# Windowed attention over a paged cache: values spread by transfers, half-tile steps and one unused product per half tile

## The diff under test

Values: the second turn on TensorE (L1062 to 1069), the copy out of PSUM (L906 to 909) and the 32x32 turn on VectorE are gone. In their place VectorE copies the fetched values into an order by token (`lay_v`), and SyncE spreads them to 88 partitions with eight transfers for each group of two tiles (`spread`). Keys are kept in two runs of 88 instead of one of 176 and are turned in quarters of a group, one per half tile. The output projection does one of its two products per half tile. At the end of each half tile of the main loop TensorE makes a product that nothing reads. In the set-up, the page matches (L591 to 607) go behind the keys' rotation, page loads and row stores on GpSimd are interleaved otherwise, the reading back of values waits for the second page set of keys, and the store of updated values is issued earlier in ScalarE's program.

```diff
+def spread(g, p):                                   # on SyncE
+    sp.wait_ge(v_laid, 2 * g + 2)
+    if not isinstance(g, int) or g >= 2:
+        sp.wait_ge(summed_o, 4 * g - 4)
+    for b2 in range(2):
+        for rg in range(TPS):
+            first = T * rg + PADDED * b2
+            to = 1024 * b2 + 2 * P * rg
+            sp.dma_start(VR[p][0:CH, to:to + 2 * P], V_LAID[p][first:first + SLOTS, :]).then_inc(v_spread[p][b2], 16)
...
+    with sp.Fori(1, NG // 2) as i:
+        for p in range(2):
+            spread(2 * i + p, p)
+            store(4 * i + 2 * p - 3, 1)
+            store(4 * i + 2 * p - 2, 0)
...
                 if q == 4:                                      # GpSimd, set-up; was q == 5
-                    pool.wait_ge(lhs_set, 1)
+                    pool.wait_ge(base_set, 1)
                     pool.wait_ge(kept_w, 4)
                     pool.wait_ge(tables_k, 4)
                     pool.wait_ge(tables_q, 4)
-                    pool.wait_ge(lhs_tok_set, 1)
                     get_base(ORDER[0])
+                if q == 5:
+                    pool.wait_ge(row_set, 1)
+                    pool.wait_ge(rows_filled, 16)
+                    put_rows(0, 3)
                 if q == 6:
-                    get_base(ORDER[1])
-                    get_base(ORDER[2])
+                    put_rows(3, 6)
-            for n in range(KC):
-                put_rows(n)
+            put_rows(6, 8)
+            get_base(0)
+            get_base(1)
+            put_rows(8, NT)
...
-                cols = slice(BW // 2 * half, BW // 2 * (half + 1))   # VectorE
+                cols = slice(BW // 4 * half, BW // 4 * (half + 1))
...
+            def lay_v(g, p, half):
+                dve.wait_ge(v_in[p], 16 * (g - p) + 32)
+                if not isinstance(g, int) or g >= 2:
+                    for b2 in range(2):
+                        dve.wait_ge(v_spread[p][b2], 32 * (g - p))
+                dve.tensor_copy(V_LAID[p].rearrange("p (o c g d) -> p c o g d", o=OFFS, c=2, d=HD)[:, half, :, :, :],
+                               VG[p].rearrange("p (g o d) -> p o g d", g=G, d=HD)[:, OFFS * half:OFFS * (half + 1), :, :]).then_inc(v_laid, 1)
...
-                turn_args = ((VG, VT, v_in, vt_set, g, p), (KG, KT, k_in, kt_set, g + 1, 1 - p))[b2]
-                        turn(*turn_args, c_)
+                        turn(KG, KT, k_in, kt_set, g + 1, 1 - p, 2 * b2 + c_)
+                    if not loop and 1 <= n <= 2:
+                        lay_v(n - 1, n - 1, c_)
+                    elif b2 == 1 and (loop or n + 1 < NT):
+                        lay_v(g + 1, 1 - p, c_)
...
+                if n == Q_FIRST + 2:                            # ScalarE, set-up; Q_FIRST is 3, was 5
+                    for i, j in enumerate(ORDER):
+                        act.wait_ge(laid, WR + i + 1)
+                        act.dma_start(upd[1][P * j:P * (j + 1), :], BASE[j][1]).then_inc(upd_v_stored[j], 16)
...
-                    act.wait_ge(rows_out, 16 * NT)
+                    act.wait_ge(rows_back[0][ORDER[1]], 16)
...
                     attend((m - 4) % 8)                         # TensorE, one half tile
...
-                    if m % 4 in (1, 2):
-                        pe.wait_ge(vt_set, n + 1)
-                    turn_v((m - 1) % 8)
                     turn_p(j - 2, (m - 2) % 8)
-                if m % 2 == 0 and (loop or 6 <= j):
-                    project_o(n - 3, 1 - m // 2 % 2)
+                if loop or 6 <= j:
+                    project_o(n - 3, 1 - m // 2 % 2, m % 2)
+                if loop or 8 <= j < NS:
+                    pe.matmul(PS[6][:, 0:P], ident, CST[:, 0:P], start=True, stop=True)
```

More of the change, by code:

```diff
@@ L56 @@
 CH = KEYS // 2
+OFFS = BLOCK // 2
 NW = WR * B
@@ L70, in constants @@
     p = np.arange(P)
-    key_slot, key_off = np.arange(KEYS) // BLOCK, np.arange(KEYS) % BLOCK
+    key = np.arange(KEYS)
+    key_slot, key_off = key % CH // OFFS, OFFS * (key // CH) + key % OFFS
     dist = (BLOCK * (key_slot - BACK) + key_off).astype(np.float64)
@@ L193, in build @@
         COVER_B = ARENA[:, 1792:1792 + WR * BLOCK // 2].bitcast(BF16)
-        SAME = [region(2048 + NW * i, NW) for i in range(2)]
-        SAME_W = [region(2816 + NW * i, NW) for i in range(2)]
+        SAME = [region(23040 + NW * i, NW) for i in range(2)]
+        SAME_W = [region(23808 + NW * i, NW) for i in range(2)]
         LHS = [sb(f"lhs{i}", P)[:, :] for i in range(2)]
@@ L205, in build @@
         KT = [region(12288, BW), region(4096, BW)]
-        VT = [region(14336, BW), region(6144, BW)]
+        V_LAID = [region(14336, BW), region(2048, BW)]
         PR = [region(4 * KEYS * i, 4 * KEYS).rearrange("p (u k) -> p u k", k=KEYS) for i in range(2)]
@@ L209, in build @@
         QT = [region(24576 + D * i, D) for i in range(2)]
-        VR = [region(25088 + 1024 * i, 1024) for i in range(2)]
+        VR = [region(6144, BW), region(25088, BW)]
         ON = [region(27136 + D * i, D) for i in range(2)]
@@ L226, in build @@
         O_PS = [PS[2 * c_ + 1][:, 2 * KEYS:2 * KEYS + 128] for c_ in range(2)]
-        P_PS, V_PS, Y_PS = PS[4:6], PS[6], PS[7][:, 0:D]
+        P_PS, Y_PS = PS[4:6], PS[7][:, 0:D]
         consts_in, ints_in, wkv_in, wq_in, wo_in, gain_in, l0_got, l0_kept, l0_first_in, l0_in = (sem(n) for n in (
@@ L258, in build @@
         v_in = [sem(f"v_in{i}") for i in range(2)]
[L259 to L262, removed]
+        kt_set, v_laid, q_scaled, qt_set, lower_set, mask_set, repeat_set = (sem(n) for n in (
+            "kt_set", "v_laid", "q_scaled", "qt_set", "lower_set", "mask_set", "repeat_set"))
+        scored, lowest, probs, p_turned, p_kept = (sem(n) for n in (
+            "scored", "lowest", "probs", "p_turned", "p_kept"))
+        v_spread = [[sem(f"v_spread{i}{b2}") for b2 in range(2)] for i in range(2)]
         inverted, summed_o, divided, at_set, y_done, y_set = (sem(n) for n in (
@@ L269, in build @@
         KC = len(KEY_CHUNKS)
-        KEY_STEPS = ((9, 18), (19, 25), (26, 30), (31, None))
+        KEY_STEPS = ((9, 12), (17, 20), (25, 28), (29, None))
         QC, QN = 8, NT // 8
-        Q_FIRST = 5
+        Q_FIRST = 3
         def table_parts(cos_tab, sin_tab, g0):
@@ L337, in _ @@
             sp.wait_ge(rows_out, 16 * NT)
+            sp.wait_ge(lhs_set, 1)
             for j in ORDER:
@@ L343, in _, with store @@
             out_tiles = out.rearrange("(j s) c t -> j (s c) t", s=TPS)
-            with sp.Fori(0, NG) as g:
+            def spread(g, p):
+                sp.wait_ge(v_laid, 2 * g + 2)
+                if not isinstance(g, int) or g >= 2:
+                    sp.wait_ge(summed_o, 4 * g - 4)
                 for b2 in range(2):
-                    sp.wait_ge(y_set, 2 * g + b2 + 1)
-                    sp.dma_start(out_tiles[bass.ds(2 * g + b2, 1)].rearrange("o p t -> p (o t)"),
-                                 Y[b2]).then_inc(y_sent[b2], 16)
+                    for rg in range(TPS):
+                        first = T * rg + PADDED * b2
+                        to = 1024 * b2 + 2 * P * rg
+                        sp.dma_start(VR[p][0:CH, to:to + 2 * P], V_LAID[p][first:first + SLOTS, :]).then_inc(v_spread[p][b2], 16)
+            def store(n, b2):
+                sp.wait_ge(y_set, n + 1)
+                sp.dma_start(out_tiles[bass.ds(n, 1)].rearrange("o p t -> p (o t)"), Y[b2]).then_inc(y_sent[b2], 16)
+            spread(0, 0)
+            spread(1, 1)
+            store(0, 0)
+            with sp.Fori(1, NG // 2) as i:
[3 more added lines that the diff above has]
+                    store(4 * i + 2 * p - 2, 0)
+            for n in range(NT - 3, NT):
+                store(n, n % 2)
             for b2 in range(2):
@@ L386, in get_base, with put_rows @@
                                             bounds_check=CACHE - 1, oob_is_err=False).then_inc(base_in[j], 16)
-            def put_rows(n):
-                pool.wait_ge(k_scaled, n + 1)
-                for j in range(*KEY_CHUNKS[n]):
+            def put_rows(a, b):
+                for j in range(a, b):
+                    for n in range(KC):
+                        if j == KEY_CHUNKS[n][0]:
+                            pool.wait_ge(k_scaled, n + 1)
                     pool.indirect_dma_start(new_rows, bass.IndirectOffsetOnAxis(row_idx[:, j:j + 1], 0), ROW[:, j, :], None,
@@ L398, in _ @@
                 w_diag(q)
-                if q == 5:
-                    pool.wait_ge(lhs_set, 1)
+                if q == 4:
+                    pool.wait_ge(base_set, 1)
                     pool.wait_ge(kept_w, 4)
@@ L465, in _ @@
             gather_new(1, VG, v_in, upd[1])
-            def asked(n):
-                return n // 2 + 2, (keys, values)[n % 2]
             for n in range(NT - 2):
[L473 to L483, removed]
+                g = n // 2 + 2
+                if n % 2 == 0 and g < NG:
+                    pool.wait_ge(kt_set, 2 * n + 4)
+                    gather_cache(g, *keys[:3])
```

(151 more changed lines are left out.)

6 lines of the change are left out of this document (removed).

## What the kernel has to compute

```python
x = x + einsum('bct,bcd->bdt', x, weights[conditions])       # 128 sequences, 32 tokens, 256 features
q, k, v = x @ Wq.T, x @ Wk.T, x @ Wv.T                       # 8 query heads, 4 key/value heads, head size 32
q, k = rope(rms(q, q_norm_scale)), rope(rms(k, k_norm_scale))
blk = block_tables[seq, pos // 16]
k_blocks[blk, :, pos % 16, :] = k                            # pages of 16 keys; the tokens are written into them
v_blocks[blk, :, pos % 16, :] = v
k_all, v_all = k_blocks[block_tables], v_blocks[block_tables]
allowed = (kpos <= pos) & (kpos > pos - 128)
p = softmax(where(allowed, q @ k_all.T * SCALE, -inf))
x = x + (p @ v_all) @ Wo.T
```

## Baseline

| what | before |
|---|---|
| median of 3 runs | 439.8 us |
| profiled execution: its time / its span | 434.47 us / 432.6 us |
| granted TensorE clock, mean | 0.898 |
| busy PE / DVE / ACT / POOL | 342.9 / 345.5 / 270.9 / 222.6 us |
| chain that ended last, by engine | PE 56%, DVE 16%, DMA 10%, POOL 9%, issue 7% |
| of it the eight page matches (L593, L594) | 1% and 1% |
| of it the row stores (L392) | 7% |

### Profiler output for the unedited kernel

The page is one execution under the profiler, slowest core; times in us unless marked ns, Lnnn a source line. Parts: engine busy times, 40 slices in busy tenths (PEclk is TensorE's granted clock), DMA queues, the critical chain, the costliest instruction groups (busy, mean ns, idle before and its releaser), DMA issues.

```text
span 432.6 us, 13047 instructions
## 1 busy us (share of the span) xinstructions
PE 342.9 (79%) x5032; PEld 261.8 (61%) x5032; DVE 345.5 (80%) x637; ACT 270.9 (63%) x869; POOL 222.6 (51%) x247
## 2 busy tenths in 40 slices
PE   0399989996041003599999999999999999999996
PEld 0177878875030001377777777777777777777774
DVE  3999976899225992866798999989898998989842
ACT  1357677645010120575788888888888887888882
POOL 1323388777800104544575767667575766756200
PEclk9999999999758555555999999999999999999998
DMA  5999396122599546322234342333334343342101
GB/s 172 270 428 323 114 379 240 50 78 78 156 290 354 185 175 230 124 72 70 78 105 141 101 133 85 114 126 118 118 89 132 100 128 99 104 143 68 48 25 38
DMA packets 39894, 63.61 MB, mean 147 GB/s; under 512 B 12827, under 2 KB 34235, under 8 KB 35424
## 3 DMA queue, kind: packets, MB, share of 16 engines
q0 software_dynamic: 11760, 33.16, 23.7%
q1 hardware_dynamic: 21376, 17.59, 13.0%
q10 hardware_dynamic: 6736, 12.58, 8.9%
HBM read 93.08 MB, written 21.50 MB: 265 GB/s over the span
## 4 chain that ended last, share of the span: by engine, by line
PE 56%; DVE 16%; DMA 10%; POOL 9%; issue 7%; SPq 1%; ACT 1%; POOLq 0%; DVEq 0%
PE bank L1080 16%; PE bank L1046 12%; PE bank L1058 8%; PE bank L1067 8%; PE bank L1090 8%; POOL new_rows L392 7%; DMA arena<-new_rows 5%; PE bank L1038 4%; DVE arena L697 2%; DMA arena<-in_v_blocks,ints 2%; POOL arena L384 1%; DMA arena<-updated_v,ints 1%; DMA consts<-in_consts 1%; DVE arena L594 1%; DVE arena L593 1%
## 5 line engine op out<-in xcount | busy, mean ns | idle before, releaser
L719 DVE STREAM_TRANSPOSE arena<-arena 128x1024 f32<-128x1024 f32 x64 | 120.8, 1890 | 9.5 <-DMA arena<-updated_v,ints 9.5
L896 ACT ACTIVATE arena<-bank,arena 128x176 f32<-128x176 f32 x256 | 99.7, 405 | 17.6 <-DVE arena L727 17.6
L727 DVE TENSOR_REDUCE arena<-bank 128x2 f32<-128x352 f32 x128 | 59.9, 507 | 29.6 <-PE bank L1046 29.6
L1080 PEld LDWEIGHTS bank<-arena 88*64 88x64 f32 x2048 | 67.2, 142 | 14.3 <-issue 10.8
L1080 PE MATMUL bank<-arena 88*64 88x32 f32 x2048 | 74.4, 227 | 0.8 <-DVE arena L742 0.2
L903 ACT ACTIVATE arena<-bank 88x512 f32<-88x512 f32 x128 | 69.0, 589 | 3.1 <-PE bank L1058 3.1
L440 POOL TENSOR_SCALAR arena<-consts,small 128x176 f32<-128x176 f32 x32 | 28.2, 881 | 67.9 <-PE bank L1046 67.8
L909 ACT ACTIVATE arena<-bank 88x512 f32<-88x512 f32 x64 | 38.0, 594 | 39.6 <-PE bank L1067 39.3
L1046 PE MATMUL bank<-arena 32*64 32x176 f32 x1024 | 57.2, 341 | 0.0
L896 ACT ACTIVATION_READ_ACCUMULATOR arena<-bank,arena 128x1 f32 x256 | 52.9, 207 | 0.0
L1067 PE MATMUL bank<-consts,arena 128*88 128x128 f32 x256 | 43.5, 296 | 7.8 <-DVE arena L719 7.7
(11 more groups left out here) (137 smaller groups left out, 530.2 us busy)
## 6 DMA issues: line engine op xcount, KB each, us to landing
x_res<-in_x SPq DMA_DIRECT2D x4, 1024.0 KB, 8.5
out<-arena SPq DMA_DIRECT2D x32, 128.0 KB, 1.7
arena<-new_rows SPq DMA_DIRECT2D x3, 1024.0 KB, 15.4
arena<-new_rows ACTq DMA_DIRECT2D x3, 1024.0 KB, 18.2
updated_k<-arena SPq DMA_DIRECT2D x3, 1024.0 KB, 9.8
updated_v<-arena ACTq DMA_DIRECT2D x3, 1024.0 KB, 6.1
consts<-in_consts SPq DMA_DIRECT2D x1, 885.5 KB, 5.0
l_rows<-q_rows SPq DMA_DIRECT2D x1, 512.0 KB, 3.0
```

The costliest lines, as they stand in the source:

```text
L719: dve.transpose(turned[p][:, cols].rearrange("p (g k o) -> p g o k", g=G // 2, o=BLOCK), buf[p][:, cols].rearrange("p (g o d) -> p g o d", ...
L727: ins = dve.tensor_reduce(NMAX[m][:, 2 * r:2 * r + 2], S_PS[2 * c_ + r][:, 0:2 * KEYS].rearrange("p (y k) -> p y k", k=KEYS), AX.X, ALU.min)
L896: ins = act.activation(PR[c_][:, u, :], S_PS[2 * c_ + r][:, KEYS * y:KEYS * (y + 1)], ACT.Exp, bias=NMAX[m][:, u:u + 1], scale=-1.0, accum ...
L1080: ins = pe.matmul(O_PS[c_][64 * x:64 * (x + 1), 64 * y + HD * r:64 * y + HD * (r + 1)], PT[m % 4][0:CH, at_:at_ + 64], VR[n2][0:CH, from_: ...
```

## Timing with the edit

The edit cost 34.4% of the run time.

The changed kernel takes 585.82 us (median of 4 runs, 585.06 to 587.06) against 437.19 us before (433.53 to 446.39): ratio 1.344, 95% interval 1.3307 to 1.3573. Forecast was 403 us. The profiled execution took 585.22 us, its span is 583.2 us, 150.6 us more than before.

A forecast was written before the change was run, and what follows sets the result against it. The prediction took TensorE at full clock to bound the attention loop, VectorE next. From about 437 us it took 17 us for the loop and 17 us for the set-up, giving 403 us, range 386 to 421 us.

The forecast's parts named there:

- that the loop would run at full clock: Attention loop: TensorE sets the pace, busy 79.62 of 80 us at full clock, one tile taking 7.49 us.
- a cost of 0.27 us: Main loop, TensorE: the added product of 128 columns should take about 0.27 us, 56 of them 15 us.
- The gain of the loop, 17 us: Attention loop: 36.5 us saved by the second turn, 15 us added, about 21 left; 17 counted because copies come bunched.
- The gain of the set-up, 17 us: Set-up: 8 us from the row stores' chain plus 9 us past the stores.
- 8 us for earlier row stores: Set-up: page loads and matches no longer stand ahead of the row stores, which ended at 110.73 us; 8 us.
- 9 us because scores no longer wait for values nor the store of values for queries: Set-up past row stores: first scores stop waiting for values, updated values' store for the last queries; 9 us.
- The risk that was named: Loop: eight transfers per group land late, TensorE stands over 3 us in 16 groups, 452 us; slower by over 2%: 0.06.

## Review

### Why the prediction was wrong

**The step that failed: that the loop would run at full clock.** The forecast took TensorE's times from the loop of before at 2.4 GHz and subtracted. The changed loop runs at 1.2 GHz from its first tile to its last: granted clock 0.50, 6.23 us a half tile (two sequences) instead of 3.745, and 56 x 2.485 = 139 of the 150.6 us that the span grew. TensorE did fewer products and was not waiting: from 215 to 578 us it was busy 362.94 of 363 us. The forecast let the clock fall only in gaps that late transfers leave; it stayed low without them.

**The main cause is that the change split the output projection over two half tiles, when the second turn of the values had gone too.** Before, the loop also began at the low clock; it rose to the full one at 204.7 us, near the end of the first projection, behind products over all 128 rows. With the projection of the changed kernel put back in one piece, nothing else changed, the clock came back and the time fell from 585.8 to 438.8 us (median of ten runs). With the split alone put into the kernel before, four runs took 437.6, 438.1, 533.7 and 614.5 us, at mean clocks from 0.902 down to 0.595, while the kernel before stayed between 433.5 and 457.5 us in 24 runs. With the removed turn's work put back as unused transposes, the projection still split, the clock rose only at 299.5 us and the time was 473.6 us (one run). So the split is enough to make the rise a matter of chance, and with the turn gone too it came in none of the changed kernel's four timed runs. What decides in a single execution whether the clock rises stays open; the two long runs left a time and a mean clock, but no trace, and the part of the missing turn rests on one run.

The Trainium skill, page "TensorE: Matmul & The Clock Gate", section "What's actually happening", says that throttled is the default, that activity releases it, and that there are two levels. The traces agree on the two levels (0.50 and 1.00 in every window of the loop without a change). The same section says that the clock is set by how busy TensorE has been of late. Busy time as the profile counts it was not enough here: TensorE was busy 80.00 of 80 us at 0.50.

**The unused product.** It was taken for a cost of 0.27 us; at full clock, beside half a projection, it takes 0.31. There its 128 columns did not bring the clock up in any of the changed kernel's runs; 512 columns in its place did, at once, and the kernel took 463.0 us, 123 us less with more work (one run). Behind a whole projection it has a use: without it the one run took 460.9 us instead of 438.8, the clock was lost in waits again and again, and only six of the twelve whole projections that began at the low clock brought it back; with the product it was three of three.

**The gain of the loop, 17 us, was right in kind and a little too large.** With a burst of wide products ahead of the loop (one run, 544.7 us) the clock rose, and for some 60 us, until a wait of 1.42 us, the changed loop ran at 3.50 us a half tile. Over 56 half tiles that would be 56 x 0.245 = 14 us less than before.

**The gain of the set-up, 17 us, was not there.** It was counted in two steps: 8 us for earlier row stores, and 9 us because scores no longer wait for values nor the store of values for queries. The row stores began 5.6 us earlier (58.89 instead of 64.45 us), but page loads now stand between them, and they ended at 112.79 instead of 110.73 us. The first scores never waited for values: the step at 174.29 us, read as the first turned keys, was the turn of values, and the first keys were turned at 161.22 us. Now they are turned at 169.66 us, because four rotations of queries, not two, stand behind the last pages of values that VectorE lays over, and the first scores came 8.7 us later. The first projection began at 207.60 instead of 203.29 us, a loss of 4 us.

**The risk that was named came in another form.** Late value transfers were to stop TensorE over 3 us in each group. In the changed kernel they stopped it twice, 9.8 us in all, both in the first tiles, and not again in the loop at half speed. With the projection whole they did so for 10.5 us, and the clock rose 16 us later than before, so the third projection began about 7 us late (226.06 instead of 219.01 us). From there a tile took 6.99 instead of 7.49 us, 14.5 us less over 29 tiles; waits for exponentials (2.3 us) and two spells at the low clock behind them (about 3 and 7 us, at half speed) took back the rest, and the spans came out equal, 432.6 us. The chain behind those waits leads back to fetched keys, for which VectorE's turns stood idle 11.3 us between 280 and 400 us, while the DMA engines were busy for a share of 0.51 to 0.69 of each 20 us (0.37 before). That the new transfers make the keys late was not tried by itself.

### What to carry to other kernels

Read the granted clock of a stretch before taking its times for a forecast, and ask which products stood before the clock rose: a change that takes those out, or spreads them, can halve TensorE's speed though it saves work, as here from 1.00 to 0.50. An edit that evens out the load can do just that. And where a loop can run at either clock, take several runs and read the clock of each: one run at either level proves little.

### What the runs showed of the hardware that was not expected

TensorE stayed at 1.2 GHz for over 360 us while busy without a gap (362.94 of 363 us), on products over 32, 64 and 88 rows with some over all 128 between. In the eight traces every rise of the clock in the attention loop stood within products over all 128 rows or less than 0.7 us behind them: at 204.7 us before and 204.2 us with the split alone, at 220.5 and 208.7 us with the projection whole, at 221.7 us with the wide product, at 299.5 us with the unused turns.

Short waits lost the clock: every fall in the loop stood in a wait of TensorE of 0.73 to 3.04 us, or less than 2 us behind one. Waits of 0.57 and 0.45 us did not lose it. The Trainium skill's page "TensorE: Matmul & The Clock Gate", section "A second HAM failure mode: psum-queue depth-cycling", tells of micro-idles between groups of matmuls that make the clock swing. The run with the whole projection and no unused product shows a swing too, mean clock 0.791, but there the falls stood at waits of 1.21 to 3.04 us.
